# Macaron block with attention and experts: bf16 one-hot matrices with three-part operands, and more score banks at the end

## What was changed

The 0/1 matrix is written in bf16. Dispatch multiplies it with x as three bf16 parts that add up to x (ScalarE rounds the first, GpSimd makes the other two). The matrix is turned in bf16, without the gates in it. The gates go to the slots by small products of the matrix with the gates in three bf16 parts; VectorE picks each slot's own expert. The experts' outputs are multiplied by the slot's gate as they are taken from PSUM and split into three bf16 parts (ScalarE, VectorE, GpSimd), and combine multiplies these with the turned matrix. The pass that multiplied the matrix by the gates (half on VectorE, half on GpSimd) is gone. Plain maxima are used for the first 16 heads too, the scores by query rotate over three banks in the last 40 heads, and the scores by key over four in the last 8. The planner's costs and the order of some steps are altered to fit. The core of the diff:

```diff
+        def matrix_buffer(m, s):
+            return free if m == 0 and s else work
+
+        DISP_TO = NT * SLOTS_B // 2
+        XPART_TO = DISP_TO + NPART * NT * C // 2
+        GPART_TO = XPART_TO + NPART * NT * E // 2
+
         def disp_of(m, s):
-            v = free[:, 0:NT * SLOTS_B] if m == 0 and s else work[:, :]
-            return v.rearrange("p (t k) -> p t k", t=NT)
+            return matrix_buffer(m, s)[:, 0:DISP_TO].bitcast(BF16).rearrange("p (t k) -> p t k", t=NT)
+
+        def xparts_of(m, s):
+            v = free[:, 2 * NC * T:2 * NC * T + XPART_TO - DISP_TO] if (m, s) == (0, 0) else matrix_buffer(m, s)[:, DISP_TO:XPART_TO]
+            return v.bitcast(BF16).rearrange("p (i t c) -> p i t c", i=NPART, t=NT)
+
+        def gparts_of(m, s):
+            return matrix_buffer(m, s)[:, XPART_TO:GPART_TO].bitcast(BF16).rearrange("p (t i e) -> p t i e", t=NT, i=NPART)
...
-        PLAIN_FROM = HEADS - 3 * NH
+        PLAIN = [*range(NH), *range(HEADS - 3 * NH, HEADS)]
+        THIRD_FROM = HEADS - 2 * NH - LEAD
+        FOURTH_FROM = HEADS - LEAD
...
+        EO_ORDER = (0, PAIR, 1)
...
-            return [("exp", m, s), ("find", m, s), NEXT, ("mark", m, s), NEXT, ("weights", m, s), ("pos", m, s), NEXT]
+            return [("split", m, s), ("exp", m, s), ("find", m, s), NEXT, ("mark", m, s), NEXT, ("weights", m, s), ("pos", m, s), NEXT]
 
         def dispatch(m, s):
-            return ([("matrix", m, s, 0), ("matrix", m, s, 1), NEXT, ("matrix", m, s, 2), ("matrix", m, s, 3), *in_parts("disp", m, s, 0),
-                     *(step for part in range(NT) for step in (("disp", m, s, 1, part), ("weight", m, s, part))), NEXT])
+            return ([("matrix", m, s, 0), ("matrix", m, s, 1), NEXT, ("matrix", m, s, 2), ("matrix", m, s, 3), ("gsplit", m, s),
+                     *in_parts("disp", m, s, 0), *in_parts("disp", m, s, 1), NEXT, ("gs", m, s), NEXT])
...
-            return steps + [NEXT] + [("eo", m, j) for j in range(3)] + [NEXT]
+            return steps + [NEXT] + [("eo", m, j) for j in EO_ORDER] + [NEXT] * 4
...
-                    + experts_turned(0) + combine(0, 0)
-                    + interleave(prepare(0), combine(0, 1) + later[NC:NC + 6]) + later[NC + 6:] + choice(1, 0)
+                    + experts_turned(0) + later[NC:NC + 7] + combine(0, 0)
+                    + interleave(prepare(0), combine(0, 1) + later[NC + 7:NC + 10]) + later[NC + 10:] + choice(1, 0)
...
         def query_bank(k, b):
 
-            return A0 + (NB * k + b) % 2
+            f = NB * k + b
+            return A0 + f % 2 if k < THIRD_FROM else (A0, A0 + 1, S0)[f % 3]
 
         def key_bank(k, b):
 
-            return B0 + (NB * k + b) % 2
+            f = NB * k + b
+            return B0 + f % 2 if k < FOURTH_FROM else (B0, B0 + 1, A0, A0 + 1)[f % 4]
...
+                    def split_x(m, s):
+                        p = xparts_of(m, s)
+                        pool.wait_ge(*full("turn", s, ("experts", m)))
+                        pool.wait_ge(x_hi[s], m + 1)
+                        pool.tensor_tensor(xn[s][:, :, :], xn[s][:, :, :], p[:, 0, :, :], ALU.subtract).then_inc(x_res[s], 1)
+                        pool.wait_ge(x_res[s], m + 1)
+                        pool.tensor_copy(p[:, 1, :, :], xn[s][:, :, :]).then_inc(x_mid[s], 1)
+                        pool.wait_ge(x_mid[s], m + 1)
+                        pool.tensor_tensor(p[:, 2, :, :], xn[s][:, :, :], p[:, 1, :, :], ALU.subtract).then_inc(x_parts[s], 1)
+
+                    def split_gates(m, s):
+                        p, g = gparts_of(m, s), gate[s][:, :, :]
+                        pool.wait_ge(disp_sb[s], NT * m + 1)
+                        pool.tensor_copy(p[:, :, 0, :], g).then_inc(g_parts[s], 1)
+                        pool.wait_ge(g_parts[s], 4 * m + 1)
+                        pool.tensor_tensor(g, g, p[:, :, 0, :], ALU.subtract).then_inc(g_parts[s], 1)
+                        pool.wait_ge(g_parts[s], 4 * m + 2)
+                        pool.tensor_copy(p[:, :, 1, :], g).then_inc(g_parts[s], 1)
+                        pool.wait_ge(g_parts[s], 4 * m + 3)
+                        pool.tensor_tensor(p[:, :, 2, :], g, p[:, :, 1, :], ALU.subtract).then_inc(g_parts[s], 1)
+
+                    def split_outputs(m, j):
+                        pool.wait_ge(*took("eo", m, j))
+                        of = [(j, 0, SC - 1)] if j < PAIR else [(s, SC - 1, SC) for s in range(PAIR)]
+                        for s, lo, hi in of:
+                            ins = pool.tensor_copy(eparts[s][:, 1, lo:hi, :], eo[s][:, lo:hi, :])
+                        ins.then_inc(e_mid, 1)
+                        pool.wait_ge(e_mid, (PAIR + 1) * m + EO_ORDER.index(j) + 1)
+                        for s, lo, hi in of:
+                            ins = pool.tensor_tensor(eparts[s][:, 2, lo:hi, :], eo[s][:, lo:hi, :], eparts[s][:, 1, lo:hi, :], ALU.subtract)
+                        ins.then_inc(e_parts, 1)
...
+                    def split_x(m, s):
+                        if (m, s) == (6, 0):
+                            act.wait_ge(*took("cv", (0, 1), 1))
+                        elif m:
+                            act.wait_ge(*full("disp", *((m, 0) if s else (m - 1, 1) if m > 1 else (0, 0)), 1))
+                        act.activation(xparts_of(m, s)[:, 0, :, :], xn[s][:, :, :], ACT.Copy).then_inc(x_hi[s], 1)
...
-                        if j < PAIR:
-                            ins = act.activation(eo[j][:, 0:SC - 1, :].rearrange("p c n -> p (c n)"), bank(b), ACT.Copy)
-                        else:
-                            for s in range(PAIR):
-                                ins = act.activation(eo[s][:, SC - 1, :], bank(b, s * P, (s + 1) * P), ACT.Copy)
-                        ins.then_inc(taken[nth["eo", m, j][0]], 1)
+                        for i, (s, c) in enumerate(turned_chunks(j)):
+                            act.wait_ge(gs_sb[s], m + 1)
+                            ins = act.activation(eparts[s][:, 0, c, :], bank(b, i * P, (i + 1) * P), ACT.Identity,
+                                                 scale=slot_gate[s][:, c:c + 1])
+                        ins.then_inc(e_hi, 1)
...
-                    def weight(m, s, t):
-                        if t % 2 == 0:
-                            return
-                        if t < NT - 1:
-                            dve.wait_ge(disp_mm[s], (NT - 1) * m + t + 1)
-                        else:
-                            dve.wait_ge(*full("disp", m, s, 1))
-                        d = disp_of(m, s)[:, t, :].rearrange("p (e k) -> p e k", e=E)
-                        dve.tensor_tensor(d, d, gate[s][:, t, :].unsqueeze(2).broadcast_to([P, E, CAP]),
-                                          ALU.mult).then_inc(weighted[s], 1)
+                    def slot_gates(m, s):
+                        dve.wait_ge(*full("gs", m, s))
+                        b, n = room("gs", m, s), NPART * E
+                        dve.tensor_tensor(picked_of(m, s).rearrange("p c (i e) -> p c i e", e=E),
+                                          bank(b, 0, SC * n).rearrange("p (c i e) -> p c i e", c=SC, i=NPART),
+                                          own_expert[:, :, :].unsqueeze(2).broadcast_to([P, SC, NPART, E]),
+                                          ALU.mult).then_inc(taken[nth["gs", m, s][0]], 1)
+                        dve.wait_ge(*took("gs", m, s))
+                        dve.tensor_reduce(slot_gate[s], picked_of(m, s), AX.X, ALU.add).then_inc(gs_sb[s], 1)
+
+                    def outputs_residue(m, j):
+                        dve.wait_ge(e_hi, (PAIR + 1) * m + EO_ORDER.index(j) + 1)
+                        b = room("eo", m, j)
+                        for i, (s, c) in enumerate(turned_chunks(j)):
+                            ins = dve.scalar_tensor_tensor(eo[s][:, c, :], bank(b, i * P, (i + 1) * P), slot_gate[s][:, c:c + 1],
+                                                           eparts[s][:, 0, c, :], ALU.mult, ALU.subtract)
+                        ins.then_inc(taken[nth["eo", m, j][0]], 1)
...
-                            if k >= PLAIN_FROM:
+                            if k in PLAIN:
...
+                            if t == 0:
+                                pe.wait_ge(x_parts[s], m + 1)
+                        for part in range(NPART):
+                            ins = mm(bank(b, 0, w), xparts_of(m, s)[:, part, t, :], disp_of(m, s)[:, t, i * w:(i + 1) * w],
+                                     t == 0 and part == 0, t == NT - 1 and part == NPART - 1)
                         if t == NT - 1:
                             ins.then_inc(filled[nth["disp", m, s, i][0]], 1)
-                        elif i == 1:
-                            ins.then_inc(disp_mm[s], 1)
+
+                    def slot_gates(m, s):
+                        pe.wait_ge(g_parts[s], 4 * (m + 1))
+                        b, n = claim("gs", m, s), NPART * E
+                        for c in range(SC):
```

(101 more changed lines are left out.)

16 lines of the change are left out of this document (1 added, 15 removed).

## The program it belongs to

```python
h = relu(x @ rW1 + rb1); h = relu(h @ rW2 + rb2)
scales = softmax(h @ rW3 + rb3)
topk_scales, topk_experts = top_k(scales, 2)
e_flat = topk_experts.reshape(B, T * 2)
onehot = one_hot(e_flat, E)
pos_excl = cumsum(onehot, axis=1) - onehot
pos = take_along_axis(pos_excl, e_flat[..., None], axis=-1)[..., 0]
keep = pos < capacity                      # capacity = 80
dispatched = zeros((E, B, capacity, C)).at[e_flat, b_idx, pos_c].set(where(keep, x_rep, 0), mode="drop")
hh = relu(einsum("ebnc,ech->ebnh", dispatched, eW1) + eb1)
eout = einsum("ebnh,ehc->ebnc", hh, eW2) + eb2
gathered = where(keep, eout[e_flat, b_idx, pos_c], 0).reshape(B, T, 2, C)
out = sum(topk_scales[..., None] * gathered, axis=2)
```

## Where the time went without the edit

| | |
|---|---|
| time, median of 3 runs | 1466.95 us (1459.01 to 1468.95) |
| profiled execution, its own time | 1470.58 us, span 1468.9 us |
| busy share of the span | TensorE 91%, VectorE 64%, ScalarE 50%, GpSimd 33% |
| TensorE busy, 0 to 160 us | 128.78 us |
| TensorE busy, 250 to 1240 us | 937.25 of 990 us (VectorE 671.99, ScalarE 529.42, GpSimd 362.31) |
| TensorE busy, 1240 to 1345 us | 85.76 of 105 us |
| TensorE busy, 1345 to 1445 us | 82.88 of 100 us |
| the chain that ended last | TensorE 77%, VectorE 14% |

### Its profile

The page is one execution under the profiler, slowest core; times in us unless marked ns, Lnnn a source line. Parts: engine busy times, 40 slices in busy tenths (PEclk is TensorE's granted clock), DMA queues, the critical chain, the costliest instruction groups (busy, mean ns, idle before and its releaser), DMA issues.

```text
span 1468.9 us, 26379 instructions
## 1 busy us (share of the span) xinstructions
PE 1330.7 (91%) x8776; PEld 824.6 (56%) x8776; DVE 937.1 (64%) x3432; ACT 736.3 (50%) x1555; POOL 490.6 (33%) x1187
## 2 busy tenths in 40 slices
PE   6888999999999999999998899799999899778885
PEld 2475457555665674555755665456755477444442
DVE  5332666665766667766666766756677776677652
ACT  2331255554655555555555454555555554455553
POOL 1001142343424333434324333433334333344431
PEclk9999899999999999999999899999999999899987
DMA  7001010010111010111101011010101111011100
GB/s 215 1 1 47 40 39 26 29 53 33 56 42 62 33 54 34 65 38 47 58 23 64 29 44 42 34 45 32 43 33 53 37 35 52 30 63 60 65 16 8
DMA packets 45068, 65.41 MB, mean 45 GB/s; under 512 B 7123, under 2 KB 33030, under 8 KB 44934
## 3 DMA queue, kind: packets, MB, share of 16 engines
q1 hardware_dynamic: 38390, 57.42, 11.3%
q10 hardware_dynamic: 6544, 6.31, 1.4%
HBM read 47.20 MB, written 15.73 MB: 43 GB/s over the span
## 4 chain that ended last, share of the span: by engine, by line
PE 77%; DVE 14%; issue 3%; ACT 2%; DMA 2%; SPq 1%; POOL 0%; ACTq 0%; POOLq 0%; DVEq 0%
PE ps L1273 71%; DVE ps L1212 3%; PE ps L1383 2%; PE ps L1286 2%; DMA krep<-kparts 2%; DVE qmax L1210 1%; PE ps L1512 1%; DVE xn L1053 1%; DVE stats L1033 1%; ACT prob L971 1%; DVE work L1114 1%; DVE x L1179 1%; DVE dispt L1176 1%; DVE mv L1036 1%; DVE dispt L1167 0%
## 5 line engine op out<-in xcount | busy, mean ns | idle before, releaser
L1212 DVE CUSTOM_DVE_ANT_0 ps<-ps,mask 128x512 f32<-128x512 f32 (+1 forms) x832 | 400.4, 506 | 279.8 <-PE ps L1273 276.6
L971 ACT ACTIVATE prob<-ps 128x384 f32<-128x384 f32 (+1 forms) x768 | 397.9, 525 | 302.1 <-PE ps L1273 292.0
L824 POOL TENSOR_SCALAR_AFFINE_SELECT prob<-prob 128x128 f32<-128x128 f32 (+1 forms) x768 | 281.7, 371 | 699.4 <-ACT prob L971 695.2
L1273 PE MATMUL ps<-krep,qrep 96*128 96x512 bf16 (+3 forms) x1024 | 276.2, 308 | 43.3 <-DVE qmax L1212 21.6
L1273 PE MATMUL ps<-qrep,krep 99*128 99x512 bf16 (+3 forms) x1024 | 272.1, 307 | 3.3 <-ACT prob L971 3.0
L1273 PE MATMUL ps<-rh,rw_sb 128*128 128x512 f32 x600 | 255.9, 597 | 9.7 <-issue 8.4
L1273 PEld LDWEIGHTS ps<-krep,qrep 96*128 96x128 bf16 x1024 | 97.9, 100 | 210.8 <-issue 109.2
L1273 PE MATMUL ps<-prob,vaug 128*9 128x512 f32 (+3 forms) x2048 | 157.0, 449 | 0.0
L1273 PEld LDWEIGHTS ps<-qrep,krep 99*128 99x128 bf16 x1024 | 91.0, 100 | 71.7 <-issue 35.1
L891 ACT ACTIVATE rh<-ps,bias 128x512 f32<-128x512 f32 x120 | 82.4, 687 | 77.2 <-PE ps L1273 75.4
L1273 PEld LDWEIGHTS ps<-rh,rw_sb 128*128 128x128 f32 x600 | 87.8, 173 | 58.5 <-issue 40.4
(11 more groups left out here) (191 smaller groups left out, 1716.3 us busy)
## 6 DMA issues: line engine op xcount, KB each, us to landing
qrep<-qparts SPq DMA_DIRECT2D x192, 96.0 KB
krep<-kparts SPq DMA_DIRECT2D x192, 96.0 KB
qparts<-qparts SPq DMA_DIRECT2D x16, 384.0 KB, 2.5
kparts<-kparts SPq DMA_DIRECT2D x16, 384.0 KB, 2.5
x<-L_attn_x SPq DMA_DIRECT2D x8, 256.0 KB, 7.2
ew_sb<-L_ffn_eW ACTq DMA_DIRECT2D x1, 2048.0 KB, 13.7
out<-x SPq DMA_DIRECT2D x8, 256.0 KB, 2.3
rw_sb<-L_ffn_rW ACTq DMA_DIRECT2D x1, 1024.0 KB, 7.4
```

What stands on the lines that cost most here:

```text
L824: pool.affine_select(out=v, in_=v, compare_op=ALU.is_ge, fill=0.0, base=0, pattern=blocks_of + [[1, P]], channel_multiplier=-1).then_inc(c ...
L971: act.activation(prob[:, k % PRING, PROB_AT[b]:PROB_TO[b]], bank(key_bank(k, b), 0, width(b)), ACT.Exp).then_inc(ex, 1)
L1212: ins = dve.tensor_tensor_reduce(out=v, in0=v, in1=mask[:, T - size:T], scale=1.0, scalar=LOWEST, op0=ALU.add, op1=ALU.max, accum_out=qmax ...
L1273: return pe.matmul(o, left, right, start=start, stop=stop, skip_group_check=True)
```

## On the chip

The edit hardly moved the run time (-0.26%).

The kernel after took 1460.57 us (1457.39 to 1465.69, 20 runs), the kernel before 1464.31 us in runs beside it (1458.51 to 1471.20, 20 runs): a ratio of 0.9974, with a 95% interval of 0.9962 to 0.9987. That is 3.7 us less, where 29 were forecast. The profiled execution spans 1459.3 us against 1468.9 before; the two profiles lie further apart than the medians.

A forecast was written before the change was run, and what follows sets the result against it. The prediction took TensorE, busy 91% of the span, to bound the kernel. Its work (-36 us, half of -72), the banks (-8) and new waits (+15) summed to -29 us: 1438 us, between 1414 and 1464.

The forecast's parts named there:

- the allowance of 15 us for new waits: Expert outputs through ScalarE, VectorE and GpSimd before combine, and x through GpSimd before dispatch: 15 us added, mostly in the prologue.
- off the path: On VectorE, the residues of the experts' outputs replace half of the weighting passes and were taken not to delay the kernel.
- That TensorE bounds the kernel: Whole kernel: TensorE is busy 91% of the span, so work taken from it should come back mostly as time.
- The sum for TensorE's work: Dispatch, combine, turns, gates and masks on TensorE: -72 us in sum, of which half, -36 us, was counted.
- three of 320 columns: Dispatch: three bf16 products need about 0.42 us instead of 0.72, over 128 products 38 us less.
- three of combine: Combine: three bf16 products of 128 columns take 0.17 us instead of 0.25 if the stationary load hides, 26 us less.
- a turn: Turning the matrix: 320 turns fall from 0.154 to about 0.06 us each, 30 us less.
- the added gates and masks: 320 small slot-gate products and 64 mask products for the first 16 heads, at 0.057 us: 22 us more on TensorE.
- the halving of the sum for overlap: TensorE's groups: busy times overlap their neighbours', so only half of -72 us was counted, -36 us.
- The banks and plain maxima: Last 48 heads: extra query banks act on 18.1 us of waits for plain maxima, of which 8 us were counted as gain.
- The feared way to slower: Unhidden weight loads, 0.11 us per short bf16 product, in combine, gates, masks, turns: ends at 1515 us; slower by over 1% 0.11.

## Afterwards

### Why the prediction was wrong

The prediction was 1438 us, 29 less than before, and the kernel took 1460.57, 0.9974 of before and 3.7 us less. The main cause: the work that the change added to VectorE and GpSimd took back most of what the change saved on TensorE, as idle time of TensorE and as a lower granted clock. With GpSimd's splits of x and of the experts' outputs cut to one column and VectorE's residues of the outputs left out, and TensorE's and ScalarE's work kept, the kernel took 1424.6 us, 36 us under the kernel after. Between the profiled executions of these two, TensorE's idle time fell from 161.7 to 138.4 us (138.2 in the kernel before), and its busy time at 1.2 GHz from 106.9 to 81.5 us, which is worth 12.7.

- The step that failed is the allowance of 15 us for new waits, "mostly in the prologue", and with it the residues counted as "off the path". The passes added to VectorE and GpSimd cost 36 us: about 23 of TensorE's idle time and 13 of clock, for which the prediction had no term. Without the 15 the prediction's sum would give 1423 us, close to the 1424.6 of the kernel without these passes.
- The waits are not mostly in the prologue, the stretch ahead of the first attention head. From before to after TensorE's idle time grew by 23.5 us, only 3.5 of them before the first head's exponentials; the attention beside the expert steps did not cover the rest. With the banks and plain maxima put back as before and the bf16 matrices kept, it grew by 30, to 168.2 us. VectorE's work grew from 937.1 to 955.7 us busy, and it lies on the path wherever TensorE waits for maxima, chosen experts or normalized x.
- One part of this is GpSimd's three passes over x. They ran while VectorE picked experts and held its small passes up: the conversion to float took 585 ns instead of 184, the sum of the two choices 641 instead of 210. With these passes on one column the kernel took 1449.0 us, 11.6 less; TensorE's wait for the chosen experts fell from 18.7 to 9.9 us, and the clock rose from 0.952 to 0.958.
- The other part is the split of the outputs, on GpSimd and on VectorE, which stood 13.1 us waiting for ScalarE and worked 22.5 us on 80 residues while the row maxima came behind them in its queue. It is worth the other 24.4 us. How this divides between the two engines is only roughly known: with GpSimd's passes over the outputs small too and the residues kept, two runs at a clock of 0.956 and 0.957 took 1443 and 1446 us, and two at 0.967 and 0.968 took 1430 and 1432.
- The clock is a part of the price. Those four runs of one kernel, with the same work, lay some 13 us apart with it. It did not simply follow TensorE's idle time: with only one of the three bf16 parts multiplied in dispatch and combine, TensorE idled longer than in the kernel after (166.0 us), and yet only 89.6 us of its work ran at 1.2 GHz. No run changed the clock alone. That the clock came back when the added passes were gone (0.953 to 0.964 in the medians, 0.965 before) is shown; what in them lowered it is not.
- That TensorE bounds the kernel, and that work taken from it comes back mostly as time, was right for work taken from TensorE alone. With only one of the three parts multiplied, TensorE was busy 74.7 us less and the time was 69.4 us less.
- The sum for TensorE's work came out right by luck: 36 us less were forecast, and its busy time fell by 33.1 us (by 40.6 counted at 2.4 GHz). The gains were counted too large, because the bf16 products took longer than assumed: three of 320 columns took 0.54 us and not 0.42, three of combine 0.19 and not 0.17, a turn 0.094 and not 0.06. So dispatch gave 24.6 us by its rows instead of 38, combine 19 instead of 26, the turns 18 (300 of the 320) instead of 30; the added gates and masks took about 22, as forecast. These rows add up to about 40 us less, so the halving of the sum for overlap was not borne out; it happened to make up for terms that were too large.
- The banks and plain maxima were forecast at 8 us and are worth 8.2: with them put back as before, the kernel took 1468.8 us. The bf16 matrices with all their added passes, taken alone, so made the kernel 0.3% slower than before.
- The feared way to slower, that short bf16 products would not hide the load of their stationary matrix and cost 0.11 us, did not come: 960 combine products took 61.9 us, 0.064 each.

### What to carry to other kernels

When work moves from the engine that sets the time to others that it waits for, price the wait at the moment, not the busy share: VectorE was busy 65% here, works in order, and was late where it counted. Put GpSimd's long passes over SBUF where VectorE has no short passes over SBUF that something waits for; here conversions, sums, comparisons and normalizing passes were held. And before a change is judged by its end result, split it: here one part was worth 8.2 us and the other cost a little more than it gave. Compare the granted clock of the runs too, since one kernel differed by some 13 us with it.

### What the runs showed of the hardware

A GpSimd pass of about 1.2 us over 512 columns held up a VectorE pass of 0.19 us until it ended (0.88 and 1.03 us in two cases, at 482 and 484 us of the trace of the kernel after, each ending 0.03 to 0.05 us after GpSimd's), while VectorE's pass that takes its tensor from PSUM stayed at 191 ns. By the busy time of its group, a bf16 product with a fresh 128-column stationary matrix and 128 columns of data took 0.064 us in a run of them (61.9 us for 960), and one with 24 columns 0.033 us (9.8 us for 300). One kernel took 1443 and 1446 us at mean granted clocks of 0.956 and 0.957, and 1430 and 1432 at 0.967 and 0.968.
